# Weight-column products on POOL and VectorE, gamma and beta at the eviction of turned x, and new orders in a four-layer graph network kernel

**Profile.** How to read it: one execution, slowest core, us unless ns; L and a number is a source line. 1 busy time by engine, 2 the same in 40 slices (tenths; PEclk the granted TensorE clock), 3 DMA queues, 4 the chain that set the end, 5 groups by cost and what they waited for, 6 DMA issues and landing times.

```text
span 232.1 us, 7502 instructions; the slowest of 8 cores (228.6 to 232.1 us)
## 1 busy us (share of the span) xinstructions
PE 216.8 (93%) x2824; PEld 193.8 (84%) x2824; DVE 190.3 (82%) x412; ACT 165.2 (71%) x427; POOL 93.7 (40%) x132
## 2 busy tenths in 40 slices
PE   7999999999969999999999998999999999996944
PEld 7988987899768998888988987979989897975933
DVE  1369689999877998988898798999777879879972
ACT  4655638278673887978884887988988594948770
POOL 5124546615172082541630847234446032726310
PEclk9999999999997999999999999999999999999997
DMA  5886474034500322030003010010010200220212
GB/s 145 192 234 152 94 198 124 9 91 130 117 31 4 87 84 61 4 114 3 1 14 95 32 48 4 23 40 10 3 45 4 93 0 14 83 90 3 78 61 90
DMA packets 16563, 15.71 MB, mean 68 GB/s; under 512 B 1936, under 2 KB 12176, under 8 KB 16528
## 3 DMA queue, kind: packets, MB, share of 16 engines
q1 hardware_dynamic: 16528, 15.23, 24.1%
HBM read 9.20 MB, written 2.10 MB: 49 GB/s over the span
## 4 chain that ended last, share of the span: by engine, by line
PE 71%; DVE 10%; ACT 5%; issue 5%; DMA 4%; SPq 3%; POOL 1%; DVEq 0%; ACTq 0%; POOLq 0%
PE banks L1216 14%; PE banks L1217 11%; PE banks L1218 11%; PE banks L1280 7%; PE banks L1419 6%; PE banks L1314 5%; PE banks L1331 5%; SPq L669 2%; PE banks L1428 2%; PE banks L1299 2%; DVE weights_A L1121 2%; DMA x_in<-x_dram 2%; DMA x_t<-x_t_dram 2%; PE banks L1413 2%; ACT banks L832 2%
## 5 line engine op out<-in xcount | busy, mean ns | idle before, releaser
L832 ACT ACTIVATE banks<-banks 128x512 f32<-128x512 f32 x64 | 34.2, 584 | 7.2 <-PE banks L1299 7.1
L1097 DVE TRANSPOSE_TENSOR_REDUCE shift_cols_A<-banks 128x16 f32<-128x512 f32 x32 | 20.4, 686 | 6.5 <-PE banks L1280 6.3
L1121 DVE SCALAR_TENSOR_TENSOR weights_A<-adj_t,banks 128x512 f32<-128x512 f32 x32 | 20.2, 679 | 2.5 <-ACT banks L832 2.5
L1121 DVE SCALAR_TENSOR_TENSOR weights_B<-adj_t,banks 128x512 f32<-128x512 f32 x32 | 20.3, 679 | 1.7 <-ACT banks L832 1.7
L1097 DVE TRANSPOSE_TENSOR_REDUCE shift_cols_B<-banks 128x16 f32<-128x512 f32 x32 | 20.1, 683 | 1.4 <-PE banks L1290 1.4
L738 POOL TENSOR_TENSOR xt_lo<-sum_t,xt_hi 128x512 fp32r<-128x512 f32 x8 | 10.9, 1357 | 23.6 <-ACT xt_hi L860 23.6
L1216 PE MATMUL banks<-w_hi_v,xt_hi 128*128 128x256 f32 (+1 forms) x64 | 20.1, 313 | 0.0
L1216 PE MATMUL banks<-w_hi_f,xt_hi 128*128 128x258 f32 x64 | 19.7, 309 | 0.3 <-DVE xt_lo L966 0.3
L1216 PE MATMUL banks<-xt_hi,w_hi_q 128*128 128x256 f32 x64 | 19.2, 299 | 0.0
L1216 PE MATMUL banks<-xt_hi,w_hi_k 128*128 128x256 f32 x64 | 18.9, 295 | 0.1
L1217 PE MATMUL banks<-w_hi_v,xt_lo 128*128 128x256 f32 (+1 forms) x64 | 18.5, 288 | 0.0
(11 more groups left out here) (200 smaller groups left out, 723.0 us busy)
## 6 DMA issues: line engine op xcount, KB each, us to landing
scratch<-weights_dram SPq DMA_DIRECT2D x11, 256.0 KB, 4.7
x_t<-x_t_dram SPq DMA_DIRECT2D x8, 256.0 KB, 3.6
x_in<-x_dram SPq DMA_DIRECT2D x8, 256.0 KB, 3.2
inv_wide_A<-inv_A SPq DMA_DIRECT2D x32, 64.0 KB, 1.9
inv_wide_B<-inv_B SPq DMA_DIRECT2D x28, 64.0 KB, 1.9
out_dram<-scratch SPq DMA_DIRECT2D x7, 256.0 KB, 2.1
adj_t<-adj_t_dram SPq DMA_DIRECT2D x8, 128.0 KB, 3.3
adj<-adj_dram SPq DMA_DIRECT2D x8, 128.0 KB, 3.6
```

Of the source, the lines that this page charges most:

```text
L832: act.activation(scores[n][:, :], scores[n][:, :], ACT.Exp, scale=-1.0).then_inc(exped[where], 1)
L1097: dve.tensor_reduce(shift_cols[where][:, n, 0:SLOTS], scores[n].rearrange("p (c q) -> p c q", q=BLOCK), axis=AX.X, op=ALU.min, apply_trans ...
L1121: dve.scalar_tensor_tensor(weights[where][:, n, :].rearrange(units, h=2), adj_t[:, G.late, :].unsqueeze(1).broadcast_to([P, 2, GROUP * P]) ...
```

**Starting point.**

| | before |
|---|---|
| median of 3 runs | 235.3 us (234.21 to 235.9) |
| profiled execution, its own time | 234.23 us |
| profiled execution, span of the slowest core | 232.1 us |
| TensorE busy | 216.8 us (93%) |
| VectorE busy | 190.3 us (82%) |
| ScalarE busy | 165.2 us (71%) |
| POOL busy | 93.7 us (40%) |

**Task.**

```python
# layer 0
q, k, v = x @ Wq.T + bq, x @ Wk.T + bk, x @ Wv.T + bv       # 8 heads of 32
attn = softmax(q @ k.T / sqrt(32) + log(clip(adj, 1e-8)))
x = layer_norm(x + (attn @ v) @ Wo.T + bo, gamma, beta)
# layers 1 and 3 (layer 3 has fc_w untransposed)
fp = x @ fc_w.T + fc_b
logits = (fp @ q_w + q_b) + (fp @ k_w + k_b).T
masked = logits + (1.0 - adj) * -1e9
x = softmax(leaky(masked)) @ fp + x
# layer 2
scores = Q @ K.T / sqrt(32) + (x @ w_g[:D])[:, None] + (x @ w_g[D:])[None, :] + b_g + log(adj + 1e-9)
x = softmax(scores) @ (x @ W_v + b_v) + x
```

**Change tried.** The products that made the two score columns of fc's weights, the folded biases and the score constants leave TensorE. POOL multiplies the raw weights by rows that a broadcast load spreads over all partitions, and VectorE adds up along the free axis (fold). The bias columns are no longer folded: gamma and beta are applied where turned x leaves PSUM, before it is split, so fc's weights are split unscaled; the bias of fc is added in the residual sum, in two passes instead of one. The low part of layer 1's x moves from VectorE to POOL. b_v of layer 2 is added to the layer's input on POOL after its split. In layer 2 the key and query rows change roles, and the column terms become eight products of 256 columns. f1_rows and f3_rows are no longer loaded; the rows are. All five orders are new. Twelve products with the identity stand in front of named steps (WARM).

```diff
+WARM = {
+    (3, "mix", "3", 0): 2,
+    (5, "mask", "3", 0): 4,
+    (6, "mask", "3", 0): 1,
+    (6, "turn_p", "3", 0): 2,
+    (6, "mix", "3", 0): 2,
+    (7, "turn_p", "3", 1): 1,
+}
...
     "gpsimd": [
-        (1, "turn_x", "0", 0), (0, "penalty", "", 0), (2, "turn_x", "0", 0), (1, "penalty", "", 0),
+        (1, "turn_x", "0", 0), (0, "product", "b", 0), (2, "turn_x", "0", 0), (0, "penalty", "", 0),
+        (0, "product", "1", 0), (1, "penalty", "", 0), (3, "turn_x", "0", 0), (0, "split", "A", 0),
...
     "sync": [
-        (0, "weight", "q0", 0), (0, "load", "x_t", 0), (0, "weight", "k0", 0), (0, "load", "cols", 0),
+        (0, "load", "x_t", 0), (0, "weight", "q0", 0), (0, "weight", "k0", 0), (0, "load", "cols", 0),
...
+                elif name == "load" and where == "rows":
+                    sp.dma_start(row_tile, ins["rows"][0:1, :].broadcast_to([P, 6 * DIM])).then_inc(rows_landed, 16)
...
-                    elif name == "bias" and where == "3":
...
-                        pool.tensor_tensor(xb_t["3"][:, G.odd, :, :], sum_t_3[G.sixth],
-                                           out_col[:, :].unsqueeze(2).broadcast_to([P, KT, GROUP * P]), ALU.add
-                                           ).then_inc(x_biased["3"], 1)
+                    elif name == "bias" and where == "2":
...
+                        pool.wait_ge(xt_ready["2"], G.no + 1)
+                        pool.tensor_tensor(sum_of("2", G), sum_of("2", G),
+                                           offset_col.unsqueeze(2).broadcast_to([P, KT, GROUP * P]), ALU.add
+                                           ).then_inc(x2_offset, 1)
+                    elif name == "product":
...
+                            pool.tensor_tensor(product_tile[where].rearrange("p (k x) e -> p k x e", x=2),
+                                               raw["f" + where].unsqueeze(2).broadcast_to([P, KT, 2, DIM]),
+                                               rows[where].unsqueeze(1).broadcast_to([P, KT, 2, DIM]), ALU.mult
+                                               ).then_inc(product_ready[where], 1)
...
                         for k in range(KT):
-                            last = act.activation(xb_t["1"][:, G.odd, k, :], bank[b][:, cols(k, GROUP * P)], ACT.Identity,
-                                                  bias=b1_col[:, k:k + 1], scale=gamma_col[:, k:k + 1])
+                            last = act.activation(x_1t[:, G.odd, k, :], bank[b][:, cols(k, GROUP * P)], ACT.Identity,
+                                                  bias=beta_col[:, k:k + 1], scale=gamma_col[:, k:k + 1])
...
+                elif name == "fold":
+                    dve.wait_ge(product_ready[n], 1)
+                    dve.tensor_reduce(folded[n][:, :], product_tile[n], axis=AX.X, op=ALU.add).then_inc(setup_dve, 1)
...
-                dve.tensor_tensor(of_graphs(result, layer, G, n), of_bank(b, layer, G, n),
-                                  of_graphs(xb_t[layer][:, G.odd, :, :], layer, G, n), ALU.add).then_inc(ready, 1)
+                mixed = bank[b].rearrange("p (k n) -> p k n", k=KT)
+                nodes = cols(n) if by_graph(layer, G.no) else slice(0, GROUP * P)
+                for k in range(KT):
+                    last = dve.scalar_tensor_tensor(result[:, k, nodes], mixed[:, k, nodes], fc_bias_col[layer][:, k:k + 1],
+                                                    x[:, k, nodes], ALU.add, ALU.add)
+                last.then_inc(ready, 1)
...
-                    elif name == "turn_x" and where == "1":
-                        dve.wait_ge(xt_hi_ready["1"], G.no + 1)
-                        low_part(xt_lo["1"][:, G.odd, :, :].rearrange("p k n -> p (k n)"), bank[b][:, :],
-                                 xt_hi["1"][:, G.odd, :, :].rearrange("p k n -> p (k n)")).then_inc(xt_ready["1"], 1)
...
-                    last = pe.matmul(score_banks("B", G)[0][r][:, :], key_rows[part, :], query_rows[part, :, :],
-                                     start=False, stop=False, skip_group_check=True)
+                for g in range(GROUP):
+                    for r in range(HALF):
+                        part = row_group(r, 4 * GROUP)
+                        last = pe.matmul(score_banks("B", G)[0][r].rearrange("p (h g m) -> p h g m", h=2, g=GROUP)[:, :, g, :],
+                                         key_rows[part, g, :], query_rows[part, :].unsqueeze(1).broadcast_to([4 * GROUP, 2, P]),
+                                         start=False, stop=False, skip_group_check=True)
...
+                        for _ in range(WARM.get((G.no, *key), 0)):
+                            pe.matmul(bank[b][:, 0:P], ident[:, :], ident[:, :], start=True, stop=True)
...
-                if name == "weight_product":
-                    return weight_product(layer, to)
-                if name == "bias_fold":
-                    return bias_fold(layer, to)
-                if name == "constant_products":
-                    return constant_products(to)
```

More of the change, by code:

```diff
@@ L142 @@
-        (5, "max", "A", 2), (0, "row_pick", "", 0), (5, "max", "A", 3), (1, "mask", "1", 0), (2, "norm", "", 0),
[4 rows of a table removed]
-        (3, "norm", "", 0), (1, "inv", "1", 0), (2, "mask", "1", 0), (6, "shift", "A", 0),
-        (4, "out_proj", "0", 0), (2, "leak", "1", 0), (5, "scale", "A", 0), (6, "weigh", "A", 0),
-        (4, "out_proj", "0", 1), (6, "weigh", "A", 1), (6, "weigh", "A", 2), (6, "weigh", "A", 3),
-        (4, "norm", "", 0), (3, "turn_x", "1", 0), (1, "mix", "1", 0), (6, "den", "A", 0), (7, "max", "A", 0),
[7 rows of a table removed]
@@ new lines @@
+        (0, "row_pick", "", 1), (6, "weigh", "A", 3), (3, "norm", "", 0), (2, "inv", "1", 0),
+        (4, "out_proj", "0", 1), (6, "den", "A", 0), (7, "max", "A", 0), (7, "max", "A", 1), (7, "max", "A", 2),
+        (7, "max", "A", 3), (7, "shift", "A", 0), (4, "norm", "", 0), (2, "mix", "1", 0), (7, "weigh", "A", 0),
[3 rows of a table added]
+        (0, "shift", "B", 0), (3, "leak", "1", 0), (7, "scale", "A", 0), (5, "norm", "", 0),
[6 rows of a table added]
+        (2, "max", "B", 2), (2, "max", "B", 3), (2, "shift", "B", 0), (6, "norm", "", 0), (5, "mask", "1", 0),
[6 rows of a table added]
@@ L190 @@
+        (3, "weigh", "B", 3), (7, "norm", "", 0), (5, "mix", "1", 0), (3, "den", "B", 0), (6, "mask", "1", 0),
[18 rows of a table added]
         (7, "inv", "3", 0), (7, "inv", "3", 1), (6, "mix", "3", 0), (7, "mix", "3", 0), (7, "mix", "3", 1),
@@ L264 @@
-        (0, "turn_x", "3", 0), (0, "bias", "3", 0), (3, "turn_x", "2", 0), (6, "rstd", "", 0),
-        (1, "sum", "2", 0), (7, "split", "A", 0), (6, "penalty", "", 0), (1, "turn_x", "3", 0),
-        (3, "cols", "2", 0), (4, "turn_x", "2", 0), (7, "rstd", "", 0), (2, "sum", "2", 0), (4, "cols", "2", 0),
-        (7, "penalty", "", 0), (5, "turn_x", "2", 0), (1, "bias", "3", 0), (2, "turn_x", "3", 0),
[5 rows of a table removed]
+        (1, "turn_x", "0", 0), (0, "product", "b", 0), (2, "turn_x", "0", 0), (0, "penalty", "", 0),
@@ new lines @@
+        (0, "product", "1", 0), (1, "penalty", "", 0), (3, "turn_x", "0", 0), (0, "split", "A", 0),
+        (0, "bias", "0", 0), (4, "turn_x", "0", 0), (0, "rstd", "", 0), (1, "split", "A", 0),
+        (2, "penalty", "", 0), (1, "bias", "0", 0), (5, "turn_x", "0", 0), (0, "turn_x", "1", 0),
+        (1, "rstd", "", 0), (1, "turn_x", "1", 0), (2, "split", "A", 0), (2, "bias", "0", 0),
+        (6, "turn_x", "0", 0), (3, "penalty", "", 0), (2, "rstd", "", 0), (3, "split", "A", 0),
+        (3, "bias", "0", 0), (0, "product", "3", 0), (0, "turn_x", "2", 0), (2, "turn_x", "1", 0),
@@ new lines @@
+        (3, "rstd", "", 0), (4, "penalty", "", 0), (4, "split", "A", 0), (7, "turn_x", "0", 0),
+        (4, "bias", "0", 0), (5, "penalty", "", 0), (0, "cols", "2", 0), (5, "bias", "0", 0),
+        (1, "turn_x", "2", 0), (5, "split", "A", 0), (4, "rstd", "", 0), (3, "turn_x", "1", 0),
+        (6, "split", "A", 0), (1, "cols", "2", 0), (6, "bias", "0", 0), (5, "rstd", "", 0),
+        (4, "turn_x", "1", 0), (0, "bias", "2", 0), (1, "bias", "2", 0), (2, "turn_x", "2", 0),
+        (6, "penalty", "", 0), (2, "bias", "2", 0), (2, "cols", "2", 0), (0, "sum", "2", 0),
@@ L273 @@
+        (0, "turn_x", "3", 0), (5, "turn_x", "1", 0), (3, "turn_x", "2", 0), (6, "rstd", "", 0),
+        (7, "split", "A", 0), (7, "bias", "0", 0), (3, "bias", "2", 0), (1, "sum", "2", 0),
+        (1, "turn_x", "3", 0), (3, "cols", "2", 0), (6, "turn_x", "1", 0), (4, "turn_x", "2", 0),
+        (7, "rstd", "", 0), (2, "sum", "2", 0), (4, "cols", "2", 0), (2, "turn_x", "3", 0),
+        (5, "turn_x", "2", 0), (7, "penalty", "", 0), (7, "turn_x", "1", 0), (3, "sum", "2", 0),
[4 rows of a table added]
     ],
     "sync": [
-        (0, "weight", "q0", 0), (0, "load", "x_t", 0), (0, "weight", "k0", 0), (0, "load", "cols", 0),
@@ L276 @@
-        (0, "weight", "v0", 0), (1, "load", "x_t", 0), (0, "load", "adj_t", 0), (0, "weight", "o0", 0),
```

(119 more changed lines are left out.)

164 lines of the change are left out of this document (37 added, 127 removed), and 404 rows, old and new, of the table ORDER.

**Forecast.** TensorE was taken to bound the kernel almost end to end. Terms 4.3 + 1.0 - 0.5 = 4.8 us off 235.3 gave 230.5 us; with some 0.4 us shown on layer 1's path, likeliest 230.9, between 227.3 and 234.3.

**After the run.** New time over old: 1.0256, so slower.

The changed kernel took 240.57 us (median of 4 runs, 239.8 to 241.63) against 235.03 us before: 1.0256 times as long, 95% interval 1.0211 to 1.03. The profiled execution took 241.28 us and its slowest core spanned 239.2 us. Spans of single cores run from 233.7 to 239.2 us; before, from 228.6 to 232.1 us.

What follows compares the result with a forecast made beforehand.

Steps and rivals of the forecast that it cites:

- What leaves TensorE counts almost in full: On TensorE, whole kernel: five fillings of small fp32 products removed, 0.86 us of the chain each, 4.3 us gained.
- VectorE gets three reductions and split residual sums, and stays at about its 190 us: On VectorE: loses 5.5 us of low parts, gains reductions and split sums, so busy time stays about 190 us.
- The column terms of layer 2: On TensorE: eight products of 256 columns replace four of 512; 0.5 us lost to extra starts.
- The identity products: On TensorE near the end: if they keep the clock up, the mix products give back 1.0 us; filled waits stay.
- The longer path of layer 1's x: From turned x to fc in layer 1: about 1.8 us longer per group, mostly hidden, some 0.4 us shown in all.
- the rival: POOL's one queue shows half of 1.8 us in each of eight groups: 7.2 us, about 237.7 us; slower by over 1%: 0.10.
- The new orders I take as neutral: Step orders of all engines: no gain or loss, since TensorE has only 15.3 us of idle time to give.

**Why the prediction was wrong.**

The forecast was 230.9 us, 4.1 us less than before; measured were 240.6 us. The main cause is POOL's three wide products, 5.0 us: with the load of rows kept and the products left out the kernel took 234.9 us, with products and load but without VectorE's sums 239.9 us. They run 2.4 us or more each, and VectorE's passes of two SBUF operands stand still beside them: with the sums left out, on one core 2.45 us instead of 0.69 us for the first shift rows (what TensorE subtracts from the scores ahead of the exponentials), in the changed kernel 2.46 us instead of 0.65 us for a low part near 72 us. At both places TensorE was waiting on VectorE's next result. Over the first 90 us TensorE waited 4.6 us for shift rows with the products and 0.8 us without (means of eight cores). Near 76 us the wait was 1.5 us on every core, and on three of the eight it was followed by the lower clock. The step that failed is thus the one that put the new work of POOL and VectorE at nothing, as work off the engine that bounds the kernel.

Point by point:

- "What leaves TensorE counts almost in full." This step failed. Five fillings of small products, priced at 4.3 us, did leave. Without the identity products TensorE's busy time was 212.7 us on the median core, 3.0 us less than before. But its idle time in the first 40 us rose from 2.7 to 6.6 us on the median core. With load, products and sums left out it was still 5.0 us, and the kernel took 234.0 us (two runs), 1 us less than before. So even without the main cause about 3 us of the 4.3 us did not come through; 2.3 us of that stand as more idle time in the first 40 us, under the new orders.
- "VectorE gets three reductions and split residual sums, and stays at about its 190 us." It did, 192.8 us, and that was the wrong number to look at. The work was put where VectorE was just becoming the engine that TensorE waits for: on core 7 it was busy 11.55 of the 12 us from 24 to 36 us, before 8.7. And POOL's new work was given no price at all beyond POOL's own queue, though it was its products that held VectorE up. The sums themselves cost 0.7 us, which is within the spread of the runs; the median core was no slower with them (235.3 us) than without (236.3 us).
- The column terms of layer 2, in twice as many products of half the size, were allowed 0.5 us more. They took 4.1 us before and 4.1 us after: no cost.
- The identity products were to bring back 1.0 us in the last mixes. The mixes did speed up, from the lower clock on all eight cores to full clock on five. But with the identity products left out they ran at full clock on four, so the gain can't be put down to them; on the slowest core the first eight still took 1.71 us with them. On the median core the span was the same with and without them, 235.3 and 235.2 us in the profiled executions. The kernel without them took 237.5 and 238.6 us, against 240.6 us with them. So no gain is shown, and a cost of up to 2.5 us stays open.
- The longer path of layer 1's x over ScalarE and POOL was to be mostly hidden, and the rival had half of it show in each group, 7.2 us, and the kernel at 237.7 us. Having the low part on POOL is a gain: with it back on VectorE the kernel took 244.3 us, 3.7 us more. The rival came nearer to the measured time, by the wrong way.
- "The new orders I take as neutral." That is not borne out: TensorE's idle time at the start rose under them, as said above. What they cost or give as a whole is not known. Under the old orders, with the new steps put in by hand, a third buffer and no identity products, the new arithmetic took 251.3 us, but that run can't tell the orders from where the steps were put. The new orders also moved the bias product (it works out a bias from the weights of out_proj) ahead of the first values, so that it needs its weights earlier; on the slowest core TensorE waited 2.2 us for them. With the load of 768 KB this wait appears on one to four cores, without it on none. On the metric the load cost 0.8 us (234.9 against 234.0 us), which two runs without it do not set clear of noise.

The Trainium skill has the rule behind the main cause, in "SBUF — State Buffer", sections "Who interferes with whom" and "SBUF: two separate sides": VectorE and GpSimd share one pair of ports, held by one instruction as a whole, and a VectorE pass with two SBUF inputs has to wait out a GpSimd instruction that reads SBUF. The trace agrees: the held-up passes ended 0.54 us after the product (18.20 against 17.66 us) and, near 72 us, 0.56 us after it (74.42 against 73.86 us), which is a little less than the 0.65 to 0.69 us they take alone. The weighing, with one operand in PSUM, took at most 0.690 us in all 64 instances of each core, though 41 of the 64 on core 7 overlapped an instruction of POOL; beside one of the wide products it stood only three times, on core 2, and took no longer. The Trainium skill's "Perfetto Trace Analysis", section "Optimizing Scalar/DVE Operations", says that moving work between the two might not help because of this pair of ports; here the low part moved from VectorE to POOL with profit, 3.7 us. The products, which came from TensorE, were placed beside VectorE's SBUF passes and cost 5.0 us.

What stays open: the wait for the port was not tried apart from the place of a product in POOL's queue, and under the new orders products at a quieter time were not tried. The slowest core lies 1.6 to 4.4 us above the median core in the runs of the changed kernel, but 1 to 3 us with the load alone. On the slowest core of the changed kernel 2.6 us of its 3.9 us were there by the end of group 0's weighings, after the 2.2 us wait for weights and the stretch at the lower clock; which of the two weighs how much was not separated. The identity products were left out only together with POOL's products in place, and whether they cost anything without these is not known.

**What to carry to other kernels.**

Before work is moved from a busy engine to an idle one, look at what the neighbours do in the same 2 us. A long instruction of POOL (GpSimd) costs VectorE what is left of its length if a pass with two SBUF operands is next in line (here up to 2.1 us of 2.4), and TensorE pays where that pass is the next link. Average busy shares do not show this, and neither does the engine's share of the chain by itself (VectorE's was 20% in the changed kernel and 19% in a run that took 234.0 us); a timeline of the stretch does. Before a speed-up on one core is put down to a step, the other cores should be looked at, with the step and without: here core 7 alone would have credited the identity products with a faster end.

**What was not expected of the hardware.**

- A POOL product of 1024 elements per partition takes 2.36 to 2.40 us; a VectorE pass of 0.65 us beside it took up to 2.79 us (core 7 at 16.41 us). It goes the other way too: where VectorE's pass had begun first, the product took up to 2.73 us. In the changed kernel all seventeen passes of two SBUF operands that began beside a product and took over 1 us ended 0.55 us after it. Over a whole run, VectorE's subtractions for the weights and its shift rows sum to 23.0 to 25.6 us per core in the changed kernel and to 20.3 to 21.2 us with the load alone.
- It is not passes of two operands alone. On core 3 of the changed kernel VectorE's scaling of 128x2 elements, which took 0.16 us on core 7, took 2.35 us beside a product:

```profile
16.32 2.35 DVE L978 TENSOR_SCALAR cols_tile<-cols_tile 128x2 f32<-128x2 f32 x1
```

```profile
15.96 2.70 POOL L732 TENSOR_TENSOR v_B<-weights_B 128x1024 f32<-128x1024 f32 x1 [3.12 <-DMA weights_B<-rows_dram]
```

- A wait of TensorE of 1.4 to 2.2 us was followed on some cores by a stretch at the lower of its two clock levels, 1.2 GHz instead of 2.4: products every 0.21 us instead of every 0.12 us for 3 us or more. After the wait near 76 us, the same 1.5 us on all eight cores, three cores fell to it and five did not. There such a wait cost up to 0.7 us more than on the others.
